# A two-layer block with routed experts: a memset, waited for, behind each indirect row transfer of the Linear stage

## The chip, the core and the metric

The kernel runs on one core of a Trainium2 chip. The core has five engines that run their own instruction queues and meet only at semaphores: TensorE (PE in the profile; PEld is its weight load), VectorE (DVE), ScalarE (ACT), GpSimd (POOL) and SyncE (SP). Sixteen DMA engines move data between HBM and the on-chip memory SBUF. TensorE's clock is granted at one of two levels, 2.4 or 1.2 GHz; the profile shows it as a share of the higher one. The metric is the device time of one execution in microseconds (us).

## What is computed

The reference is a block of two layers on x of shape 4 x 1024 x 128 (4096 tokens of 128 values), all float32. The change lies in the second layer, between its linear attention and its routed experts:

```python
    x = L0_attn_x
    xn = _layernorm(x)
    s = _L0_attn_ref(xn, ...)        # differential attention, causal softmax
    g = _silu(_L0_ffn_ref(xn, ...))  # feed-forward with FP4-rounded operands
    x = x + s * g
    xn = _layernorm(x)
    s = _L1_attn_ref(xn, ...)        # linear attention, no softmax
    g = _silu(_L1_ffn_ref(xn, ...))  # 2 of 8 experts per token
    x = x + s * g

    # _L1_ffn_ref, for each token x:
    probs = jax.nn.softmax(x @ wg.T)
    topk_w, topk_idx = jax.lax.top_k(probs, 2)       # then normalised to sum 1
    y = jnp.einsum('tei,ehi->teh', silu(x @ w1[e]) * (x @ w3[e]), w2)
    out = jnp.einsum('te,teh->th', expert_w, y)
```

## The kernel before

The program is a row of stages, each closed by a barrier of all engines: setup, projection, attention (with the first feed-forward beside it), Linear, Expert. A stage is a `with phase(...)` block (L79): it ends when every engine has run out its queue, GpSimd's last instruction there being a DRAIN.

**Linear stage** (`linear_phase`, L964 on). The work runs over four batches `u` of 1024 tokens (8 tiles of 128). For each batch VectorE normalises the first layer's heads, TensorE projects them, VectorE multiplies by the gate (`gate`, which writes `linear_gated`), and GpSimd adds that into `x` (`add_x`, L1252). VectorE then makes the statistics and the normalised rows (`stat`, `norm`), TensorE the router's logits and the linear attention. The order on each engine is written out by hand in its function `turn(u, ...)`, which `run` calls for u = 0 to 3.

**Routing.** Tokens are routed in two sets of two batches, so 16 tiles a set. Each token goes to two experts. Its row of 129 values (128 and a mark) lies twice in SBUF, in `rows[0]` and its copy `rows[1]`, which SyncE makes. When a set's choices are known, VectorE computes for each row the slot in the HBM tensor `slots` that it belongs to (`place_pairs`, into `slot_index`). GpSimd then sends the rows there with indirect DMAs: `scatter_rows` (L956) issues one transfer for each tile t and choice c, 128 rows each, 32 a set. Of the 64 in all, 38 are issued in the Linear stage, and this is their order on GpSimd:

- in `turn(1)`: `add_x(2)`, then `scatter(0, NOW)`: 8 transfers, as soon as the first set's slots are known;
- in `turn(2)`: `add_x(3)`, then `scatter(NOW, 2 * TS)`: 24 transfers, the rest of set 0;
- behind the turns: once set 1's slots are known, 6 transfers (`SOON` = 3 tiles); then GpSimd waits for the landing of all 38.

SyncE waits for the landing of the first 32 and then loads the first slots (`load_tiles`, L949). The other 26 transfers are issued in the Expert stage.

**Expert stage** (`expert_phase`). It walks over 13 bodies of 6 slots of 128 rows each. For a slot TensorE multiplies by the weights of its expert, ScalarE and VectorE apply the gate, and GpSimd sends the result rows to their token's place with an indirect DMA (`send`, L1621 to L1626): it copies three goals (L1621), waits for that copy, raises a semaphore (L1625), and issues the transfer (L1626).

In the names of the trace: `slots<-rows,slot_index` is a transfer of `scatter_rows`, `x<-x,linear_gated` is `add_x`, `expert_goal_now<-expert_goal` the copy of goals, `attn_out<-linear_ps_b` ScalarE's copy of the linear attention's result.

Of the kernel before, what the change touches and what calls it, by code (L numbers as in the profile page):

```python
# [2 lines left out]

# [13 lines left out]
P = 128  # L19
# [26 lines left out]
SOON = 3  # L46
# [905 lines left out]
def scatter_rows(pool, m, rows, scattered):  # L952

    for t, c in rows:
        g, j = divmod(t, SET * T // P)
        pool.indirect_dma_start(m.slots, bass.IndirectOffsetOnAxis(m.slot_index[g][c][:, j:j + 1], 0),  # L956
                                m.rows[c][:, t * ROW:(t + 1) * ROW], None).then_inc(scattered, 16)


def linear_phase(nc, io, m):  # L960
# [3 lines left out]
    with phase(nc, "linear") as (sb, bank, sem), ExitStack() as ctx:  # L964
# [17 lines left out]
        LG, SG, TS = TB * EXPERTS, SET * TB * EXPERTS, SET * TB  # L982
# [8 lines left out]
        count, n_tiles, lead, first, end = (sb(n, c) for n, c in (  # L991
            ("count", EXPERTS), ("expert_tiles", EXPERTS), ("lead", EXPERTS * EXPERTS), ("first_tile", EXPERTS),
            ("end_tile", EXPERTS)))
# [10 lines left out]
            "stat_made", "mom_made", "sdev_made", "rstd_made"))  # L1004
        normed, x_turned, xt_kept = ([sem(f"{n}{h}") for h in range(2)] for n in ("normed", "x_turned", "xt_kept"))
        row_copied = sem("row_copied")
        row_marked, x_loaded, soon_scattered = sem("row_marked"), sem("x_loaded"), sem("soon_scattered")
        const_made, logits_made, hot_made, rank_made = (sem(n) for n in (
            "const_made", "logits_made", "hot_made", "rank_made"))
        route = [sem(f"route{i}") for i in range(ROUTE_STEPS)]  # L1010
        index_made, scatter_go, scattered, words_made = (sem(n) for n in (
            "index_made", "scatter_go", "scattered", "words_made"))
# [17 lines left out]
        def run(eng, turn):  # L1030

            for u in range(BATCH):
                turn(u, heads=u + 2 < BATCH, tokens=u + 1 < BATCH, result=u >= 1)
# [7 lines left out]
        @block.sync  # L1045
        def _(sp):
            sp.dma_start(m.wg, io["wg_laid"]).then_inc(wg_loaded, 16)
            sp.dma_start(m.w13, io["w13_laid"]).then_inc(w_loaded, 16)
            sp.dma_start(m.w2, io["w2_laid"]).then_inc(w_loaded, 16)
            rows = [m.rows[c].rearrange("p (t c) -> p t c", c=ROW) for c in range(2)]  # L1050
            for u in range(BATCH):

                for h in range(2):
                    sp.wait_ge(normed[h], u + 1)
                once(sp, row_copied, 16 * u)
                sp.dma_start(rows[1][:, u * TB:(u + 1) * TB, 0:C],
                             rows[0][:, u * TB:(u + 1) * TB, 0:C]).then_inc(row_copied, 16)
            sp.wait_ge(row_copied, 16 * BATCH)
            sp.wait_ge(w_loaded, 32)

            sp.wait_ge(scattered, 16 * 2 * TS)
            for i in range(2):
                load_tiles(sp, m, 0, i).then_inc(x_loaded, 16)
            sp.wait_ge(x_loaded, 16 * 2)
# [183 lines left out]
        @block.gpsimd  # L1248
        def _(pool):
            def add_x(u):  # L1250
                pool.wait_ge(gated, u + 1)
                nc.gpsimd.tensor_tensor(batch(m.x, u), batch(m.x, u), prod, ALU.add).then_inc(x1_made, 1)  # L1252

            def scatter(n, end):

                pool.wait_ge(row_copied, 16 * SET)
                pool.wait_ge(index_made, 1)
                pool.sem_inc(scatter_go, 1)
                scatter_rows(pool, m, [(t, c) for t in range(TS) for c in range(2)][n:end], scattered)


            for c in range(2):
                nc.gpsimd.iota(m.rows[c].bitcast(U32).rearrange("p (t c) -> p t c", c=ROW)[:, :, C], pattern=[[2 * P, TILES]],
                               base=SPARE + c * P, channel_multiplier=1).then_inc(row_marked, 1)

            nc.gpsimd.memset(before, 1.0).then_inc(const_made, 1)
            nc.gpsimd.memset(earlier, 1.0).then_inc(const_made, 1)
            nc.gpsimd.iota(tile_no.rearrange("p (j e) -> p j e", e=EXPERTS), pattern=[[1, SLOTS], [0, EXPERTS]], base=0,
                           channel_multiplier=0)
            pool.wait_ge(const_made, 3)  # L1270
            nc.gpsimd.affine_select(out=before, in_=before, compare_op=ALU.is_ge, fill=0.0, base=-1,
                                    pattern=[[1, P]], channel_multiplier=-1).then_inc(const_made, 1)
            grid8 = earlier.rearrange("p (a b) -> p a b", b=EXPERTS)
            nc.gpsimd.affine_select(out=grid8, in_=grid8, compare_op=ALU.is_ge, fill=0.0, base=-1,
                                    pattern=[[1, EXPERTS], [-1, EXPERTS]], channel_multiplier=0).then_inc(const_made, 1)
            def turn(u, heads=True, tokens=True, result=True):
                if tokens:
                    add_x(u + 1)

                if u == SET - 1:  # L1280
                    scatter(0, NOW)
                if u == SET:
                    scatter(NOW, 2 * TS)

            add_x(0)
            pool.wait_ge(row_marked, 2)
            run(pool, turn)

            pool.wait_ge(row_copied, 16 * BATCH)
            pool.wait_ge(index_made, SETS)  # L1290
            pool.sem_inc(scatter_go, 1)
            scatter_rows(pool, m, [(t, c) for t in range(TS, TS + SOON) for c in range(2)], soon_scattered)
            pool.wait_ge(scattered, 16 * 2 * TS)
            pool.wait_ge(soon_scattered, 16 * 2 * SOON)

# [588 lines left out]
def build(nc, io, out):  # L1884
    with ExitStack() as ctx:
# [29 lines left out]
        m.x_pairs = [sb(f"x_pairs{i}", TRIO * ROW) for i in range(2)]  # L1915
        m.body_experts = sb("body_experts", BODIES, U32)
        linear_phase(nc, io, m)
        expert_phase(nc, io, out, m)

# [44 lines left out]
```

## Time and profile before

| | |
|---|---|
| time, median of 3 runs | 838.6 us (837.8 to 839.22) |
| the profiled execution | 837.49 us, its span 835.8 us |
| busy in the span | PE 642.7 us, DVE 587.8, ACT 488.0, POOL 367.9 |
| mean granted clock of TensorE | 0.875 |
| Linear stage | from 492.4 us to 626.5 us |
| Expert stage | from 626.5 us to the end |
| indirect transfers of rows | 64, busy 62.0 us, mean 968 ns |
| indirect transfers of results | 78, busy 76.2 us, mean 977 ns |

The span runs from the first to the last instruction of the core; 1.7 us of the execution lie around it. Busy time is that of an engine's own instructions. The time in which a DMA moves its bytes is not part of it: a DMA issued by GpSimd shows the time in which GpSimd writes its descriptors. A row of the timeline gives start, duration, engine, line, operation and tiles, and in brackets the idle time of the engine before it, with what ended it; "issue" there means that nothing in the profile released it.

### The profile page before, as it was taken

What the parts mean: (1) busy time and instruction counts of PE and PEld (TensorE: products, weight loads), DVE (VectorE), ACT (ScalarE), POOL (GpSimd) and SP (SyncE); (2) the same over time, 40 slices, a digit from 0 to 9 for tenths busy, and PEclk for the clock granted to TensorE, in tenths of its full rate; (3) what the DMA queues carried; (4) which work ended last, traced back from release to release, by engine and by line L of the source; (5) the groups of instructions that cost most, each with busy time, mean ns of one, the idle gap of its engine ahead of it and who ended that gap; (6) DMA issues with size and microseconds to landing.
All of it is one profiled execution on the core that took longest, in us unless ns stands there. A gap on an engine that the chain in (4) does not pass through costs nothing. (4 is left out here: it accounts for less than half of the span.)

```text
span 835.8 us, 14515 instructions
## 1 busy us (share of the span) xinstructions
PE 642.7 (77%) x4401; PEld 335.8 (40%) x4402; DVE 587.8 (70%) x1444; ACT 488.0 (58%) x832; POOL 367.9 (44%) x522
## 2 busy tenths in 40 slices
PE   2457555999999999999999945787849878998820
PEld 1234332333333333333333324575635545564510
DVE  3899995778787887878787745877635444577734
ACT  2366775889888888888888911243315333444431
POOL 0224433444444444444444311115755777666643
PEclk9777765999999999999999965888769998999965
DMA  5100006940000000000000031001222222243341
GB/s 135 57 26 13 25 1 124 140 87 27 25 25 25 25 25 25 25 25 25 25 25 3 1 130 47 26 23 33 80 57 67 80 66 72 75 122 100 94 133 50
DMA packets 52979, 45.33 MB, mean 54 GB/s; under 512 B 5936, under 2 KB 47216, under 8 KB 52688
## 3 DMA queue, kind: packets, MB, share of 16 engines
q1 hardware_dynamic: 45600, 34.97, 16.7%
q0 software_dynamic: 4544, 9.35, 3.3%
q10 hardware_dynamic: 2800, 0.58, 0.3%
q8 instruction: 17, 0.28, 0.1%
q14 instruction: 18, 0.15, 0.1%
HBM read 15.72 MB, written 16.59 MB: 39 GB/s over the span
## 5 line engine op out<-in xcount | busy, mean ns | idle before, releaser
L728 ACT ACTIVATE attend_prob<-attend_ring 128x1024 f32<-128x1024 f32 (+1 forms) x320 | 281.1, 943 | 25.0 <-PE attend_ring L854 22.0
L677 POOL TENSOR_SCALAR_AFFINE_SELECT attend_prob<-attend_prob 128x256 f32<-128x256 f32 x256 | 125.7, 516 | 141.6 <-ACT attend_prob L728 139.9
L874 PE MATMUL attend_ps_o<-attend_prob,attend_v_slot 128*32 128x512 f32 (+3 forms) x1536 | 158.5, 501 | 0.0
L1626 POOL DMA_INDIRECT expert_outputs<-expert_y_out,expert_goal_now x78 | 76.2, 977 | 51.7 <-POOL expert_goal_now L1621 20.2
L854 PE MATMUL attend_ring<-attend_qk_slot 32*128 32x512 f16 (+3 forms) x768 | 83.2, 335 | 11.4 <-ACT attend_prob L728 5.1
L1812 PE MATMUL expert_ps_h<-w,expert_x_t 128*128 x156 | 88.8, 653 | 0.5 <-ACT expert_x_t L1746 0.5
L1759 ACT ACTIVATE expert_tanh<-expert_ps_h 128x256 f32<-128x256 f32 x78 | 30.0, 385 | 93.7 <-PE expert_ps_h L1812 93.7
L956 POOL DMA_INDIRECT slots<-rows,slot_index x64 | 62.0, 968 | 36.2 <-issue 36.2
L854 PEld LDWEIGHTS attend_ring<-attend_qk_slot 32*128 32x128 f16 x768 | 23.1, 91 | 119.8 <-issue 64.7
L1834 PE MATMUL expert_ps_y<-w,expert_hidden_t 128*128 x312 | 53.2, 294 | 13.7 <-DVE expert_y_out L1684 12.5
L1668 DVE SCALAR_TENSOR_TENSOR expert_silu<-expert_tanh,expert_ps_h 128x256 f32<-128x256 f32 x78 | 32.6, 418 | 41.8 <-ACT expert_tanh L1759 41.7
L874 PEld LDWEIGHTS attend_ps_o<-attend_prob,attend_v_slot 128*32 128x32 f32 x1536 | 33.8, 109 | 44.0 <-issue 40.0
L1834 PEld LDWEIGHTS expert_ps_y<-w,expert_hidden_t 128*128 128x128 f32 x312 | 42.1, 196 | 21.4 <-issue 20.2
L395 POOL TENSOR_TENSOR project_parts_k<-project_rotated_k,project_parts_k 128x1024 f16<-128x1024 f32 x8 | 17.1, 2133 | 57.1 <-ACT project_parts_k L437 57.1
L474 PE MATMUL project_ps_qkv<-att_w,project_xn_t 128*128 128x384 f32 x64 | 33.8, 691 | 6.5 <-issue 3.7
L1684 DVE COPY expert_y_out<-expert_ps_y 128x128 f32<-128x128 f32 x78 | 22.2, 285 | 20.2 <-DMA expert_outputs<-expert_y_out,expert_goal_now 15.3
L685 POOL TENSOR_TENSOR attend_head_square<-v_all 128x512 f32 (+1 forms) x8 | 8.3, 1041 | 63.7 <-DVE v_all L757 63.7
L1823 PE MATMUL expert_ps_a<-ident,expert_hidden 128*128 128x128 f32 x156 | 30.7, 279 | 5.8 <-DVE expert_hidden L1671 5.7
L1671 DVE TENSOR_TENSOR expert_hidden<-expert_silu,expert_ps_h 128x256 f32<-128x256 f32 x78 | 32.8, 420 | 2.7
L463 PE MATMUL project_ps_turn<-ident,project_parts_q 128*128 128x128 f16 x128 | 16.6, 271 | 23.5 <-ACT qk_parts L406 22.9
L1750 ACT ACTIVATE expert_hidden_t<-expert_ps_a 128x256 f32<-128x256 f32 x78 | 30.3, 388 | 6.3 <-PE expert_ps_a L1823 6.1
L1252 POOL TENSOR_TENSOR x<-x,linear_gated 128x1024 f32<-128x1024 f32 x4 | 9.4, 2356 | 52.4 <-DVE linear_gated L1084 52.3
(238 smaller groups left out, 1301.2 us busy)
## 6 DMA issues: line engine op xcount, KB each, us to landing
attend_qk_slot<-qk_parts SPq DMA_DIRECT2D x16, 512.0 KB, 2.9
slots<-attend_zeros SPq DMA_DIRECT2D x26, 193.5 KB, 10.5
x_pairs<-slots SPq DMA_DIRECT2D x26, 193.5 KB, 2.6
expert_y_in<-expert_outputs SPq DMA_DIRECT2D x8, 512.0 KB, 4.5
xn_all<-project_xn SPq DMA_DIRECT2D x8, 256.0 KB, 2.3
w<-w_laid SPq DMA_DIRECT2D x1, 2048.0 KB, 7.7
rows<-rows SPq DMA_DIRECT2D x4, 512.0 KB, 3.7
out<-expert_result SPq DMA_DIRECT2D x8, 256.0 KB, 2.3
```

Of the source, the lines that this page charges most:

```text
L474: ins = nc.tensor.matmul(qkv4[:, j, 0:3 * C], xn_t[odd][:, j * P:(j + 1) * P], m.att_w[:, 0:3 * C], start=True, stop=True)
L677: ins = nc.gpsimd.affine_select(out=edge, in_=edge, compare_op=ALU.is_ge, fill=0.0, base=0, pattern=[[0, 2], [1, P]], channel_multiplier=-1)
L728: nc.scalar.activation(probs(k, pair)[:, :, 0:width], scores[:, :, 0:width], ACT.Exp, scale=HD ** -0.5).then_inc(exp_made[u][pair], 1)
L854: ins = nc.tensor.matmul(dst[:, s * QC + at:s * QC + at + cols], qk_slot[slot][rows, T + j * P:T + (j + 1) * P], qk_slot[slot][rows, qc * ...
L874: ins = nc.tensor.matmul(ps_o[RB * s:RB * (s + 1), off:QC], v4[slot][:, j, s], probs(k, s // 2)[:, s % 2, at:at + cols], start=j == 0, sto ...
L956: pool.indirect_dma_start(m.slots, bass.IndirectOffsetOnAxis(m.slot_index[g][c][:, j:j + 1], 0), m.rows[c][:, t * ROW:(t + 1) * ROW], None ...
L1626: pool.indirect_dma_start(m.outputs, bass.IndirectOffsetOnAxis(goal_now[i][:, j:j + 1], 0), y_out[i][:, j * P:(j + 1) * P], None).then_inc ...
L1668: nc.vector.scalar_tensor_tensor(out=silu[c], in0=th[c], scalar=1.0, in1=ps_h[c][:, 0:EI], op0=ALU.add, op1=ALU.mult).then_inc(silu_made[s ...
L1671: nc.vector.tensor_tensor(act_e[c], silu[c], ps_h[c][:, EI:2 * EI], ALU.mult).then_inc(a_made[s], 1)
L1812: nc.tensor.matmul(ps_h[s % 3], x_t[s % 3], m.w13[:, ds(expert * (2 * EI), 2 * EI)], start=True, stop=True).then_inc(h_made[s], 1)
L1823: ins = nc.tensor.transpose(ps_a[s % 2][:, c * P:(c + 1) * P], act_e[s % 3][:, c * P:(c + 1) * P], m.ident)
L1834: ins = nc.tensor.matmul(ps_y[:, 0:P], act_t[s % 2][:, c * P:(c + 1) * P], m.w2[:, ds(expert * EI + c * P, P)], start=c == 0, stop=c == 1)
```

## The change

A new function `scatter_spaced` takes the place of `scatter_rows` at its two calls in the Linear stage. It issues the same transfers in the same order, one by one, and behind each clears a scratch tile of 128x256 float32 (`idle`, read by nobody) and waits on GpSimd for that memset. The semaphore `idled` counts over all 38. The 26 transfers of the Expert stage still call `scatter_rows` itself.

```diff
+import itertools
@@ linear_phase
         row_copied = sem("row_copied")
+        idle, idled = sb("idle", 2 * P), sem("idled")
@@ its @block.gpsimd
+            gaps = itertools.count(1)
+
+            def scatter_spaced(rows, sent):
+
+                for one in rows:
+                    scatter_rows(pool, m, [one], sent)
+                    nc.gpsimd.memset(idle, 0.0).then_inc(idled, 1)
+                    pool.wait_ge(idled, next(gaps))
+
             def scatter(n, end):
 
                 pool.wait_ge(row_copied, 16 * SET)
                 pool.wait_ge(index_made, 1)
                 pool.sem_inc(scatter_go, 1)
-                scatter_rows(pool, m, [(t, c) for t in range(TS) for c in range(2)][n:end], scattered)
+                scatter_spaced([(t, c) for t in range(TS) for c in range(2)][n:end], scattered)
@@ behind the turns
             pool.wait_ge(row_copied, 16 * BATCH)
             pool.wait_ge(index_made, SETS)
             pool.sem_inc(scatter_go, 1)
-            scatter_rows(pool, m, [(t, c) for t in range(TS, TS + SOON) for c in range(2)], soon_scattered)
+            scatter_spaced([(t, c) for t in range(TS, TS + SOON) for c in range(2)], soon_scattered)
             pool.wait_ge(scattered, 16 * 2 * TS)
             pool.wait_ge(soon_scattered, 16 * 2 * SOON)
```

The lines of the new kernel are numbered one to eleven higher. Only GpSimd's queue has more instructions than before. First the place where the eighth transfer, the last `add_x` and the ninth transfer stand in it, before (waits and event instructions are not listed):

```order
L956 DMA slots<-rows,slot_index_0 9984x129
L956 DMA slots<-rows,slot_index_1 9984x129
L1252 TENSOR_TENSOR x<-x,linear_gated 128x1024
L956 DMA slots<-rows,slot_index_0 9984x129
L956 DMA slots<-rows,slot_index_1 9984x129
```

And the same place in GpSimd's queue with the change:

```order
L957 DMA slots<-rows,slot_index_0 9984x129
L1262 MEMSET linear_idle 128x256
L957 DMA slots<-rows,slot_index_1 9984x129
L1262 MEMSET linear_idle 128x256
L1254 TENSOR_TENSOR x<-x,linear_gated 128x1024
L957 DMA slots<-rows,slot_index_0 9984x129
L1262 MEMSET linear_idle 128x256
L957 DMA slots<-rows,slot_index_1 9984x129
```

A memset now stands between any two transfers, and one between the eighth transfer and `add_x`; behind `add_x` the next transfer follows as it did.

The second place is the end of the stage on GpSimd, from the last two transfers to the first instructions of the Expert stage, before:

```order
L956 DMA slots<-rows,slot_index_0 9984x129
L956 DMA slots<-rows,slot_index_1 9984x129
L964 UNCONDITIONAL_BRANCH
L95 ISA
L1614 UNCONDITIONAL_BRANCH
L1638 IOTA expert_spare_row 128x6
L956 DMA slots<-rows,slot_index_0 9984x129
```

And with the change:

```order
L957 DMA slots<-rows,slot_index_0 9984x129
L1262 MEMSET linear_idle 128x256
L957 DMA slots<-rows,slot_index_1 9984x129
L1262 MEMSET linear_idle 128x256
L965 UNCONDITIONAL_BRANCH
L96 ISA
L1625 UNCONDITIONAL_BRANCH
L1649 IOTA expert_spare_row 128x6
L957 DMA slots<-rows,slot_index_0 9984x129
```

The last memset stands between the last transfer and the close of the stage; what follows in the Expert stage has the order that it had.

## Rows read from the trace of the kernel before

**Rows 1.** The page's first line.
```profile
span 835.8 us, 14515 instructions
```

**Rows 2.** Groups of GpSimd, 569 to 621: count | busy, mean ns | idle before, releaser.
```profile
L956 POOL DMA_INDIRECT slots<-rows,slot_index x38 | 37.0, 974 | 27.7 <-issue 27.7
```

**Rows 3.** Timeline of GpSimd, 565 to 620: start us, duration us, line, operation.
```profile
569.87 1.17 POOL L956 DMA_INDIRECT slots<-rows,slot_index  x1 [16.59 <-issue]
...
578.93 0.96 POOL L956 DMA_INDIRECT slots<-rows,slot_index  x1 [0.31 <-issue]
579.92 2.37 POOL L1252 TENSOR_TENSOR x<-x,linear_gated 128x1024 f32<-128x1024 f32 x1
582.45 0.98 POOL L956 DMA_INDIRECT slots<-rows,slot_index  x1 [0.17 <-issue]
...
611.84 0.96 POOL L956 DMA_INDIRECT slots<-rows,slot_index  x1 [0.31 <-issue]
...
619.44 0.96 POOL L956 DMA_INDIRECT slots<-rows,slot_index  x1 [0.30 <-issue]
```

**Rows 4.** Timeline of all engines, 609 to 640.
```profile
614.27 21.11 SPq L949 DMA_DIRECT2D x_pairs<-slots  x4
...
620.43 1.02 ACT L1338 ACTIVATE attn_out<-linear_ps_b 128x1024 f32<-128x1024 f32 x1 [3.87 <-PE linear_ps_b L1457]
...
626.54 0.14 POOL L1638 IOTA expert_spare_row<- 128x6 uint32 x1 [6.14 <-POOLq L96]
...
627.57 0.98 POOL L956 DMA_INDIRECT slots<-rows,slot_index  x1 [0.89 <-issue]
```

**Rows 5.** Lines L964 and L1500, closing instructions: duration ns min/median/max, start.
```profile
L964 POOLq COMPARE_BRANCH  x1: 38/38/38, 621.9 to 621.9; - x1
L964 POOLq DRAIN  x1: 3162/3162/3162, 622.1 to 622.1; - x1
...
L1500 POOLq DRAIN  x1: 9880/9880/9880, 824.5 to 824.5; - x1
```

**Rows 6.** Memsets of GpSimd: two groups, then the timeline of 132 to 136.
```profile
L701 POOL MEMSET attend_v_slot<- 128x1024 f32 x2 | 1.9, 968 | 0.0
...
L1266 POOL MEMSET linear_tokens_before<- 128x128 f32 x1 | 0.2, 200 | 0.0
...
132.98 1.88 POOL L701 MEMSET attend_v_slot<- 128x1024 f32 x2
134.91 0.21 POOL L704 MEMSET attend_v_slot<- 128x32 f32 x2
135.19 0.87 POOL L666 COPY attend_v_slot<-v_all 128x256 f32<-128x256 f32 x1
```

**Rows 7.** The chain of waits, 640 to 652: start us, us, what.
```profile
642.65 0.96 POOL slots L956
...
643.61 0.21 POOL expert_goal_now L1621
...
643.85 0.04 POOLq L1625
643.89 0.56 issue
644.44 0.02 POOLq L1625
644.46 0.19 issue
644.65 0.38 POOL expert_outputs L1626
```

**Rows 8.** The chain of waits, 634 to 637.3, behind the event instruction of L1625.
```profile
636.46 0.76 issue
```

**Rows 9.** A stretch: us busy by engine, then TensorE's clock, DMA share, GB/s.
```profile
628.50:630.00 1.50, 1.50 (x4) 0.61 (x3) 0.79 (x4) 0.69 (x3) 1.00 (x2) 0.50 0.18 55
```

**Rows 10.** Timeline of 757 to 761.
```profile
758.40 0.59 POOL L1621 COPY expert_goal_now<-expert_goal 128x3 uint32 x1
```

## The prediction

> **What bounds the kernel now.** The page was read first, for the span [rows 1], then the stretch in which the change works, the Linear stage. The reader is to see three things there.
>
> GpSimd issues 38 indirect transfers in this stage, between 569.87 and 620.4 us, and its idle time between them is put down to no other engine [rows 2]. They run in three lots [rows 3]: eight; then the addition into `x` for the last batch; then 24; then, with no gap of their own, the six of `SOON`. Back to back they start every 1.265 us: 0.96 us of work and 0.30 us of idle ahead of the next. The addition starts at 579.92, 0.03 us behind the eighth transfer. So it was waiting for its turn on GpSimd and for nothing else, and whatever stretches the eight moves it, and with it the statistics of the last batch on VectorE and all that hangs on them.
>
> The last transfer starts at 619.44. A transfer lands some 2.4 us after its start: SyncE, which waits for the 32 of set 0, loads slots at 614.27, and the 32nd started at 611.84 [rows 3, 4]. Hence the last lands at about 621.84, and GpSimd's closing branch stands at 621.9. ScalarE's last copy ends at 620.43 + 1.02 = 621.45 [rows 4]. GpSimd is therefore last by 0.4 us. Then comes its DRAIN, 3.16 us, the barriers, and at 626.54 the Expert stage [rows 4, 5]. GpSimd's queue sets the end of the Linear stage, and nobody can enter the next one before it.
>
> **What the change adds.** Behind each of the 38 transfers stand a memset of 128x256 float32 and a wait for it, ahead of the next instruction of the same queue. Nothing is removed. The copies that other engines make, the order on them and the 26 later transfers in the Expert stage stay as they are.
>
> *The memset.* The trace has 128 columns at 0.20 us and 1024 at 0.97 [rows 6], so 0.77 / 896 = 0.86 ns a column; 256 columns come to 0.20 + 128 x 0.00086 = 0.31 us. Behind a transfer an ordinary instruction starts at once: the copy at 643.61 follows the transfer of 642.65 + 0.96 without a gap [rows 7]. So the 0.31 us lie bare.
>
> *The wait.* GpSimd's queue must see the memset's semaphore before the next transfer. Between ordinary instructions of GpSimd such a wait on itself is cheap: 134.91 follows the memsets that end at 134.86, and the copy at 135.19 the two that end at 135.12 [rows 6]. Ahead of an indirect transfer it isn't, and that is the term which decides. After the little copy of goals (643.61 + 0.20) comes the event instruction that waits for it (0.04), then 0.56 us until the sequencer has reached the next event instruction, then 0.19 until the transfer starts, at 644.65: 0.84 us from the copy's end to the transfer [rows 7]. The same 0.76 us stand behind a wait on VectorE [rows 8]. I read this as work of the sequencer on each indirect transfer, 0.56 us, plus 0.19 to its start. Back to back it hides under the transfer before (0.96 us), which leaves the 0.30. A wait for the memset ahead of it lays it bare. In the change this wait stands on the transfer itself and not on an event instruction, so I take 0.84 - 0.04 = 0.80 us. The bounds: 0.76 [rows 8] from below if the sequencer's part still follows the wait, 0.89 from above (the first transfer of the Expert stage, behind an instruction that it does not even wait for [rows 4]).
>
> Per gap: 0.31 + 0.80 - 0.30 = 0.81 us more; the transfers would start every 2.07 us (0.96 + 0.31 + 0.80).
>
> *How many gaps.* 7 in the first lot, 23 in the second, 5 in the last: 35 x 0.805 = 28.2 us. Between the second lot and the last the wait falls together with two others on an event instruction, so the full 0.84 counts: 0.31 + 0.84 - 0.30 = 0.85. Ahead of the addition the memset and a plain wait of 0.05 come in and the 0.03 goes: 0.33. Behind the addition nothing changes, since its 2.37 us cover the sequencer's part (0.17 idle at 582.45 [rows 3]). The last memset and its wait lie under the 2.4 us of the last transfer's landing, at no cost; without that cover they would cost 0.4. Sum: 28.2 + 0.85 + 0.33 = **29.4 us**, all on the queue that ends the stage.
>
> *What else moves.* The addition starts 7 x 0.805 + 0.33 = 6.0 us later, and its followers on VectorE, TensorE and ScalarE too; the last copy of ScalarE would end at 627.4, but GpSimd's last transfer lands at 651.2. So this delay has 23 us of cover and costs nothing. SyncE's loads of slots begin at 614.27 + 6.0 + 23 x 0.805 = 638.8 and are done before 651. TensorE stands idle longer, from some 626 to 656. Its granted clock is at the lower level, 1.2 GHz (0.50), when the Expert stage begins, and still at 628.5 to 630 [rows 9]. It can't begin colder; if it stayed down 3 us longer, that would cost up to 1.5 us, which only the range gets. The DRAIN of 3.16 us follows 38 transfers; the one at the end of the kernel, 9.88 us, of which 8.6 lie behind GpSimd's last addition, follows 104 [rows 5]. Both are 0.083 us a transfer, so I leave it at 3.16. Should spacing let that work be done earlier, 3.2 us come off: the low bound. From VectorE the memsets can be held up on their way: the copy of three goals, 0.20 us as a rule, took 0.59 beside two-input work of VectorE [rows 7, 10]. At 0.38 us for four of them that is 1.5 us, the rest of the high bound.
>
> **The sum against the times.** The profiled execution took 837.5 us with a span of 835.8; the median of the runs is 838.6. Nothing outside the span changes. 838.6 + 29.4 = 868.0 us.
>
> **Rivals.**
> 1. *The sequencer's part is done before the wait.* If the queue works on the transfer while the memset runs, and only its last step waits, the 0.56 us stay hidden, and a transfer starts 0.17 us (as behind the addition) to 0.33 us behind the memset. Per gap that is 0.31 + 0.17 - 0.30 = 0.18 to 0.34, x 35 = 6.3 to 11.9, with the 1.2 of the two special places 846 to 852, the middle 849 us. For it: no row has an indirect transfer that carries a late wait itself. Against it: before 636.46 the sequencer sat behind a late event instruction with time for the next transfer's work, and did none of it [rows 8]. The Trainium skill, Perfetto Trace Analysis, section "DMA Instruction — SWDGE (GPSIMD)", draws these transfers with decode and push first, then the wait for semaphores in a queue behind the sequencer; by that rule the time would be this rival's, 849 us. No row here shows such a wait, and the nearest ones speak against it.
> 2. *The wait takes nothing.* Memset and wait fit into the 0.30 us of idle between transfers. Then only the two special places are left, 1.2 us: 839.8 us, within the noise. Against it: 0.31 us fill the gap by themselves, and a transfer's start has its own 0.17 us even under full cover.
> 3. *Faster.* The 0.96 us of a transfer hold a wait for earlier ones still in flight (two are, at 2.4 us to landing); spaced out, it falls away. This decides from the point where a transfer takes under 0.96 - 0.81 = 0.15 us; at zero it would give 838.6 - 35 x 0.155 + 1.2 = 834 us. Against it: after 2.37 us of other work, and after 0.89 us of idle, a transfer still took 0.98 [rows 3, 4].
> 4. *Much slower.* Most memsets are held up beside VectorE as in [rows 10]: 38 x 0.38 = 14 us more, 882 us. For the second half of the stretch there is hardly any VectorE work, so it would have to be another mechanism.
>
> **How the numbers follow.** The forecast has 80%, rival 1 10%, rival 2 3%, rival 3 2%, rival 4 and what else lies above 5%. The predicted time is the forecast's, 868.0. Its range: with a memset of 0.26 us (two of 0.968 take 1.88 together, so 0.05 of each lies under its neighbour [rows 6]) and a gap of 0.76, 35 x 0.72 + 1.0 = 26.2, and without the DRAIN 23.0: 861 us; with a gap of 0.89, 35 x 0.90 + 1.2 = 32.7, and 1.5 for VectorE or the clock: 873 us. That holds the 8 in 10, and rivals 1 to 4 stay outside. About 0.2% (1.7 us) is what a measurement of this kernel can tell from no change. Slower by more than that: 0.95; within: 0.03 (rival 2); faster: 0.02 (rival 3).
>
> **What the profile afterwards would show.** Transfers of the Linear stage every 2.07 us instead of 1.265, each with 0.96 of work; memsets of 0.31 right behind them; 0.80 us of idle ahead of each transfer (0.2 to 0.3 would be rival 1); the addition at 585.9; the last transfer at 648.8; DRAIN still 3.16; the Expert stage from 655.9, 29.4 later, and from there to the end the same 209.2 us. The forecast is wrong if the gap behind the memset is not 0.76 to 0.89, if the DRAIN shrinks, or if the Expert stage's own length moves.

## The result, and the profile after

| | before | with the change |
|---|---|---|
| median of 8 runs | 838.47 us (837.4 to 841.27) | 851.96 us (850.28 to 854.21) |
| profiled execution, its span | 837.49, 835.8 us | 851.99, 850.3 us |
| first transfer to first instruction of the Expert stage | 56.67 us | 68.24 us |
| Expert stage | 209.3 us | 210.0 us |

The ratio is 1.0158 (95% interval 1.0141 to 1.0176). The change makes the kernel slower, by 13.5 us where 29.4 were forecast, and the time lies outside the predicted range of 861 to 873 us. It lies at the upper edge of what rival 1 gave (846 to 852).

The profile after has 40 instructions more, 38 memsets among them. Page, first lines:

```profile
span 850.3 us, 14555 instructions
...
PE 647.3 (76%) x4401; PEld 339.9 (40%) x4402; DVE 588.6 (69%) x1444; ACT 487.8 (57%) x832; POOL 380.0 (45%) x560
```

The groups of GpSimd in 565 to 640 us (count | busy us, mean ns | idle before, with releasers), which answer to [rows 2]:

```profile
L957 POOL DMA_INDIRECT slots<-rows,slot_index x38 | 36.9, 972 | 27.3 <-issue 16.8 <-POOL linear_idle L1262 10.5
L1262 POOL MEMSET linear_idle<- 128x256 f32 x38 | 12.4, 326 | 0.0
L1254 POOL TENSOR_TENSOR x<-x,linear_gated 128x1024 f32<-128x1024 f32 x1 | 2.3, 2333 | 0.1
```

The 38 transfers take what they took. The memsets add 12.4 us of work. But the idle time ahead of the transfers is 27.3 us against 27.7 before (16.6 of it lie ahead of the first transfer in both): it only has another name. The timeline of GpSimd shows the rhythm (start us, duration us, then in brackets the idle time before, with what ended it). It answers to [rows 3]:

```profile
572.10 1.17 POOL L957 DMA_INDIRECT slots<-rows,slot_index  x1 [16.59 <-issue]
573.28 0.32 POOL L1262 MEMSET linear_idle<- 128x256 f32 x1
573.88 0.97 POOL L957 DMA_INDIRECT slots<-rows,slot_index  x1 [0.28 <-POOL linear_idle L1262]
574.85 0.33 POOL L1262 MEMSET linear_idle<- 128x256 f32 x1
575.45 0.97 POOL L957 DMA_INDIRECT slots<-rows,slot_index  x1 [0.28 <-POOL linear_idle L1262]
...
584.27 0.33 POOL L1262 MEMSET linear_idle<- 128x256 f32 x1
584.68 2.33 POOL L1254 TENSOR_TENSOR x<-x,linear_gated 128x1024 f32<-128x1024 f32 x1
587.17 0.99 POOL L957 DMA_INDIRECT slots<-rows,slot_index  x1 [0.16 <-issue]
...
624.28 0.33 POOL L1262 MEMSET linear_idle<- 128x256 f32 x1
625.45 0.97 POOL L957 DMA_INDIRECT slots<-rows,slot_index  x1 [0.84 <-POOL linear_idle L1262]
...
633.30 0.96 POOL L957 DMA_INDIRECT slots<-rows,slot_index  x1 [0.28 <-POOL linear_idle L1262]
634.26 0.33 POOL L1262 MEMSET linear_idle<- 128x256 f32 x1
640.34 0.13 POOL L1649 IOTA expert_spare_row<- 128x6 uint32 x1 [5.75 <-POOLq L97]
```

A transfer starts 0.28 us behind the memset that it waits for, not 0.80. From start to start it is 1.57 us (573.88 to 575.45) against 1.265, so 0.305 more for each gap. One place alone shows 0.84: the transfer at 625.45, ahead of which the wait for the memset falls together with two others, on an event instruction. (That is an instruction which only waits for semaphores and raises one; `sem_inc` makes it. It runs on GpSimd's sequencer, the part that reads the queue; the trace lists it as POOLq.)

With that the stage adds up: 35 gaps x 0.305 = 10.7; the place at 625.45, 0.33 + 0.84 - 0.30 = 0.87; ahead of and in the addition 0.34 (0.41 from the eighth memset's start to the addition's where there were 0.03, and 2.33 for the addition instead of 2.37). That is 11.9 us. One transfer of the kernel before took 1.24 us, 0.28 more than its neighbours, and no transfer does so here; 11.6 are left, and 68.24 - 56.67 is 11.6.

The stage's close, lines L965 and L1511 (duration ns min/median/max, start), which answer to [rows 5]:

```profile
L965 ACTq DRAIN  x1: 1054/1054/1054, 626.7 to 626.7; - x1
...
L965 POOLq COMPARE_BRANCH  x1: 38/38/38, 635.7 to 635.7; - x1
L965 POOLq DRAIN  x1: 3167/3167/3167, 635.9 to 635.9; - x1
...
L1511 POOLq DRAIN  x1: 9882/9882/9882, 839.0 to 839.0; - x1
```

GpSimd is last here by 8 us: ScalarE is through at 627.7 and GpSimd's branch stands at 635.7, 2.4 us behind the start of the last transfer. The DRAIN has its old length. TensorE begins the Expert stage at 1.2 GHz, as it did in [rows 9]; the same 1.5 us of that stage, by engine, then clock, DMA share and GB/s:

```profile
642.30:643.80 1.50, 1.50 (x4) 0.61 (x3) 0.83 (x3) 0.69 (x3) 0.96 (x1) 0.50 0.18 55
```

The profiled execution is 14.5 us longer than the one before. 11.6 lie in this stage and 0.7 in the Expert stage. The other 2.2 lie ahead of the first transfer (572.10 against 569.87), where the change touches nothing.

### The profile page after: what moved, and what is told of

It is laid out like the page before. It is cut to its first block and busy times, and to the rows that moved or that the text cites. A ratio compares the mean times of both kernels' runs of the same rounds, so it can differ in the third digit from the quotient of the medians.

```text
span 850.3 us, 14555 instructions
## 1 busy us (share of the span) xinstructions
PE 647.3 (76%) x4401; PEld 339.9 (40%) x4402; DVE 588.6 (69%) x1444; ACT 487.8 (57%) x832; POOL 380.0 (45%) x560
## 5 line engine op out<-in xcount | busy, mean ns | idle before, releaser
L475 PE MATMUL project_ps_qkv<-att_w,project_xn_t 128*128 128x384 f32 x64 | 36.4, 737 | 6.5 <-issue 3.7
L686 POOL TENSOR_TENSOR attend_head_square<-v_all 128x512 f32 (+1 forms) x8 | 8.3, 1041 | 63.6 <-DVE v_all L758 63.6
L1814 PE MATMUL expert_ps_x<-ident,x_pairs 128*128 128x128 f32 x78 | 22.6, 293 | 15.8 <-PEq L97 13.7
```

Source lines behind the costliest of these rows:

```text
L475: ins = nc.tensor.matmul(qkv4[:, j, 0:3 * C], xn_t[odd][:, j * P:(j + 1) * P], m.att_w[:, 0:3 * C], start=True, stop=True)
```

## The experiments

The theory after the result: **GpSimd's sequencer spends some 0.56 us on each indirect transfer. It does this before the transfer's own wait ends, but it can't begin before the wait of an event instruction in front of the transfer ends.** A late wait is one that is not yet fulfilled when the engine comes to it. On the transfer itself it then costs nothing to speak of, and the change costs its memsets. Rivals: the wait is what costs and the memset rides along; a late wait costs 0.28 us wherever it stands; only a part of the gaps is on the path; the tile's place in memory or some other side of the edit costs 2 us.

All runs of the spaced transfers and their controls side by side. "Idle" is the time ahead of a transfer, "stage" runs from the first transfer of the Linear stage to the Expert stage's first instruction (the IOTA of GpSimd). Each median stands beside the median of the kernel before on the same chip.

| kernel | memset, idle | stage | Expert stage | median, before | ratio (95%) |
|---|---|---|---|---|---|
| before | -, 0.30 | 56.7 | 209.3 | | |
| the change | 0.33, 0.28 | 68.2 | 210.0 | 852.0, 838.5 | 1.0158 (1.0141 to 1.0176) |
| the same, again | 0.33, 0.28 | 68.3 | 210.4 | 853.3, 840.6 | 1.0148 (1.0124 to 1.0172) |
| wait on an event | 0.33, 0.82 | 87.3 | 211.0 | 871.2, 841.2 | 1.0357 (1.0341 to 1.0372) |
| early wait | 0.33, 0.165 | 63.6 | 210.2 | 847.2, 841.2 | 1.0064 (1.0049 to 1.0079) |
| 1024 columns | 0.97, 0.28 | 91.9 | 210.1 | 875.6, 841.2 | 1.0402 (1.0381 to 1.0423) |
| no memset, no wait | -, 0.30 | 56.3 | 210.5 | 841.6, 841.2 | 0.9999 (0.9988 to 1.0010) |
| one column, no wait | 0.12, 0.19 | 56.5 | 212.2 | 840.4, 840.6 | 0.9999 (0.9983 to 1.0014) |

**The wait on an event instruction.**

```diff
                     nc.gpsimd.memset(idle, 0.0).then_inc(idled, 1)
                     pool.wait_ge(idled, next(gaps))
+                    pool.sem_inc(idle_seen, 1)
```

> The changed kernel, with one event instruction more behind each wait for the memset, so that the wait stands on the event instruction and no longer on the next transfer (on the addition's side it makes next to no difference). Theory (GpSimd's sequencer spends some 0.56 us on each indirect transfer, ahead of that transfer's own wait but not ahead of an event instruction's wait): the idle time ahead of each transfer rises from 0.28 us to the 0.84 that the one place of this form (625.45) shows already; 35 gaps x 0.56 = 19.6 us more than the changed kernel, 852.0 + 19.6 = 871.6 us; by the prediction's 0.80 us instead of 0.84, 870. Rival (a wait on a memset costs 0.28 us wherever it stands, and the 0.84 at 625.45 comes from the two other waits that meet there): 852 to 854 us.

Its timeline of GpSimd:

```profile
573.27 0.96 POOL L957 DMA_INDIRECT slots<-rows,slot_index  x1 [0.83 <-POOL linear_idle L1262]
574.24 0.33 POOL L1262 MEMSET linear_idle<- 128x256 f32 x1
575.38 0.96 POOL L957 DMA_INDIRECT slots<-rows,slot_index  x1 [0.81 <-POOL linear_idle L1262]
576.35 0.33 POOL L1262 MEMSET linear_idle<- 128x256 f32 x1
```

The same wait, moved from the transfer to an event instruction of 17 ns in front of it, makes every gap 0.54 us longer. The stage is 19.0 us longer than with the change (19.6 expected). The median, 871.2 us where 871.6 were expected, fits in part by luck: the kernel before took 841.2 us on this chip and not 838.5, and over it these are 30.0 us where 33.1 were expected. This kernel is in effect the one that the prediction described: 0.81 us forecast a gap, 0.82 + 0.33 - 0.30 = 0.85 measured, and 29.4 us in all against 30.0. The rival with 852 to 854 us is out.

**The wait made early.** Four parts of a tile of 1024 columns in turn, each wait for the memset three places back (the wider tile is left out here):

```diff
-                    nc.gpsimd.memset(idle, 0.0).then_inc(idled, 1)
-                    pool.wait_ge(idled, next(gaps))
+                    k = next(gaps)
+                    at = 2 * P * (k % 4)
+                    nc.gpsimd.memset(idle[:, at:at + 2 * P], 0.0).then_inc(idled, 1)
+                    if k > 3:
+                        pool.wait_ge(idled, k - 3)
```

> The changed kernel with four scratch tiles in turn, and a wait for the memset three places earlier in place of the newest, so that no transfer waits for anything that is still running; the memsets are the same. Theory (the memset's own time is the cost, and the wait takes nothing beyond the start of a transfer): 0.17 to 0.30 us of idle ahead of each transfer, 0.33 of memset; 852.0, and down to 852.0 - 35 x 0.11 = 848.1 us if a transfer starts after 0.17 us as behind the addition. Rival (the wait is the cost, and a memset without it would fit into the 0.30 us of idle that were there): 839 to 841 us.

Its timeline of GpSimd:

```profile
599.09 0.96 POOL L957 DMA_INDIRECT slots<-rows,slot_index  x1 [0.17 <-POOL linear_idle L1264]
600.05 0.34 POOL L1264 MEMSET linear_idle<- 128x256 f32 x1
600.55 0.96 POOL L957 DMA_INDIRECT slots<-rows,slot_index  x1 [0.17 <-POOL linear_idle L1264]
...
621.10 0.96 POOL L957 DMA_INDIRECT slots<-rows,slot_index  x1 [0.17 <-issue]
```

The profile still names the memset as releaser, but 0.165 us is also what a transfer needs behind the addition, where it waits for nothing. So a late wait on the transfer costs 0.28 - 0.165 = 0.11 us, some 4 us over 35 gaps. The transfer at 621.10 is the first of the last six; in the change it had 0.84 us ahead of it, and here 0.17 with the same event instruction in front. So an event instruction costs nothing by itself, only its late wait does. The stage is 4.6 us shorter than with the change. The rest is the memsets' own time: 0.33 + 0.165 - 0.30 = 0.195 a gap, 6.8 us; the stage is 6.95 us longer than before, the median 6.0. The rival by which the memset fits into the old gap (839 to 841 us) is out for 256 columns. The theory's "the wait takes nothing" was a little too round.

**A wider memset.**

```diff
-        idle, idled = sb("idle", 2 * P), sem("idled")
+        idle, idled = sb("idle", 8 * P), sem("idled")
```

> The changed kernel with a scratch tile of 1024 columns instead of 256. Theory (every gap of GpSimd's queue is on the path, and costs the memset's own time): memsets of 0.98 us instead of 0.326, idle ahead of each transfer still 0.28 us, 36 x 0.65 = 23.5 us more, plus 0.65 ahead of the addition: 852.0 + 24.1 = 876 us. Rival (the memset runs beside the sequencer's 0.56 us, so that only what exceeds it counts): a longer memset leaves 0.17 us of idle, and 872 us. Rival (only a part of the gaps lies on the path): 865 us or less.

Its timeline of GpSimd:

```profile
600.71 0.97 POOL L957 DMA_INDIRECT slots<-rows,slot_index  x1 [0.28 <-POOL linear_idle L1262]
601.68 0.97 POOL L1262 MEMSET linear_idle<- 128x1024 f32 x1
602.92 0.96 POOL L957 DMA_INDIRECT slots<-rows,slot_index  x1 [0.28 <-POOL linear_idle L1262]
```

The idle time stays 0.28 and the stage grows by 23.7 us over the change (24.1 expected). All gaps lie on the path, those ahead of the addition too, which starts some 8 us later than before without anything behind it being felt. The rival with 0.17 us of idle is out too: a memset three times as long leaves the same gap, so with the 0.33 us memset nothing of the 0.56 was left bare.

**The tile without memsets.** The new function then issues the transfers one by one and does nothing else; tile and semaphore stay.

```diff
                 for one in rows:
                     scatter_rows(pool, m, [one], sent)
-                    nc.gpsimd.memset(idle, 0.0).then_inc(idled, 1)
-                    pool.wait_ge(idled, next(gaps))
```

> The kernel before, with the scratch tile and its semaphore allocated and the transfers issued through the new function one by one, but no memset and no wait. It tells how much of the difference of 13.5 us is not in the gaps: they account for 11.6 us, and the changed kernel's profile shows the first transfer of the Linear stage 2.2 us later than the kernel before, ahead of anything that the change touches. Theory (that is noise from one execution to another): 838.5 us, ratio 1.000. Rival (the tile's place in memory shifts what lies behind it, or the program's length does): 840 to 841 us.

```profile
601.44 0.96 POOL L957 DMA_INDIRECT slots<-rows,slot_index  x1 [0.30 <-issue]
602.71 0.96 POOL L957 DMA_INDIRECT slots<-rows,slot_index  x1 [0.30 <-issue]
```

Its timeline of GpSimd is that of the kernel before, and so is its time. Neither the tile nor the form of the code costs anything.

**The change once more.**

> The changed kernel once more, on another chip. From the first transfer of the Linear stage to the Expert stage its profile took 68.24 us and that of the kernel before 56.67, so 11.6 us are accounted for; the medians differ by 13.5. Theory (the rest is spread between executions): a difference of 11 to 13 us, ratio 1.013 to 1.0155. Rival (something beside the gaps costs 2 us, and the control without memsets lacks it): 13.5 us again, ratio 1.016.

12.7 us over the kernel before, 11.6 of them in the stage again. Over all kernels with memsets the medians stand 2 us above to 1 us below what their stages account for (13.5 and 12.7 for 11.6, 30.0 for 30.6, 6.0 for 7.0, 34.4 for 35.2). So a fixed sum of 2 us beside the gaps is not seen. One thing stays open. With the memsets of 256 or more columns the first transfer starts at 570.9 to 572.9 us in all five profiles; in the nine others it starts at 568.7 to 572.3. No run tells whether that is chance.

**The shortest memset.** One column, each memset to a column of its own, no wait between transfers (left out here: the tile is 38 columns wide, and one wait for all the memsets stands behind the last):

```diff
-                    nc.gpsimd.memset(idle, 0.0).then_inc(idled, 1)
-                    pool.wait_ge(idled, next(gaps))
+                    k = next(gaps)
+                    nc.gpsimd.memset(idle[:, k - 1:k], 0.0).then_inc(idled, 1)
```

> The changed kernel with memsets of one column each, every one to a column of its own, and without waits between transfers. Back to back a transfer starts 0.30 us behind the end of the one before; behind a memset that it does not wait for only 0.165. Theory (the 0.165 us hold behind any ordinary instruction, since the sequencer's 0.56 us lie under 0.96 of work): 0.96 + 0.06 to 0.10 of memset + 0.165 = 1.19 to 1.23 us from start to start against 1.265, so 35 gaps take 1.4 to 2.7 us off GpSimd's queue; but ScalarE's last copy ends 0.4 us ahead of GpSimd's last landing, so the stage and the kernel gain 0.4 us at most: 0 to 0.4 us less than before, ratio 0.9995 to 1.000. Rival (a short memset does not cover the sequencer's work, or every instruction adds a start of its own): transfers every 1.3 us or more, and 1 us or more over before.

Its timeline of GpSimd:

```profile
600.51 0.96 POOL L957 DMA_INDIRECT slots<-rows,slot_index  x1 [0.19 <-issue]
601.47 0.12 POOL L1263 MEMSET linear_idle<- 128x1 f32 x1
601.78 0.96 POOL L957 DMA_INDIRECT slots<-rows,slot_index  x1 [0.19 <-issue]
```

The time is as expected, its reason is not: transfers start every 1.265 us, as back to back, where 1.19 to 1.23 were expected. The memset fills a part of the 0.30 us and shortens nothing. So, as far as memsets of 0.12 and 0.33 us show, the gap between two transfers is the larger of 0.30 us and memset + 0.165; what sets the 0.30 was not found.

**The other way round: to take the 0.56 us out.** The kernel before has this pattern itself, ahead of the first transfer of every three in the Expert stage [rows 7]. The wait for the copy of goals is put on the transfer in all sends outside loops, which are the ten sends (of three transfers each) of bodies 0 to 4 and the four of the last two bodies (`late` is true there; inside the loops the order is the old one):

```diff
-                pool.wait_ge(goal_set[i], b + 1)
+                late = isinstance(b, int)
+                if not late:
+                    pool.wait_ge(goal_set[i], b + 1)
                 for j in range(TRIO):
                     pool.wait_ge(y_kept[TRIO * i + j], b + 1)
                     pool.sem_inc(send_go, 1)
+                    if late and j == 0:
+                        pool.wait_ge(goal_set[i], b + 1)
```

> The kernel before with one thing exchanged, for the sends of the Expert stage that stand outside loops (the ten of the first five bodies and those of the last ones): the event instruction ahead of the first transfer of three waits for the result rows alone, and the wait for the little copy of goals stands on the transfer itself. Before, 0.84 us lie between that copy and the transfer (0.56 of them between two event instructions). Theory (the sequencer's 0.56 us run ahead of a transfer's own wait): the gap becomes 0.28 us, the ten early sends are 5.6 us shorter, and since GpSimd works without idle time from 640 to 700 us, most of that is gained: 833 to 836 us where the kernel before has 838.5, ratio 0.993 to 0.997. Rival (the 0.56 us belong to the first transfer behind any ordinary instruction and its wait): 0.84 us of idle still, ratio 1.000. Rival (another engine is next behind GpSimd): the gap falls to 0.28, but ratio 0.999 to 1.000.

Its timeline of GpSimd:

```profile
643.66 0.96 POOL L956 DMA_INDIRECT slots<-rows,slot_index  x1 [0.30 <-issue]
644.62 0.19 POOL L1621 COPY expert_goal_now<-expert_goal 128x3 uint32<-128x3 uint32 x1
645.09 0.98 POOL L1630 DMA_INDIRECT expert_outputs<-expert_y_out,expert_goal_now  x1 [0.28 <-POOL expert_goal_now L1621]
```

0.28 us where [rows 7] had 0.84, with another instruction ahead, on another semaphore. The median is 835.04 us against 840.61, ratio 0.9937 (0.9912 to 0.9961), and the Expert stage takes 204.2 us instead of 209.3. Ten early sends at 0.56 us were to give 5.6 us. The first of them waits for VectorE's rows anyway, 4.5 us before and 4.6 here; in the other nine the gap falls, and 9 x 0.56 = 5.0 us is what the stage gains. A pure exchange of two waits does it.

With the other waits on the transfers too:

```diff
                 for j in range(TRIO):
+                    if late and j:
+                        pool.sem_inc(send_go, 1)
                     pool.wait_ge(y_kept[TRIO * i + j], b + 1)
-                    pool.sem_inc(send_go, 1)
+                    if not (late and j):
+                        pool.sem_inc(send_go, 1)
```

> As the run before it, and in the same sends the second and third transfer carry the wait for their result rows themselves too, behind an event instruction that waits for nothing. Where GpSimd has work without a break nothing changes (0.30 us ahead of these transfers in both). Where it waits for VectorE's copy of the rows, the transfer should start 0.28 us behind that instead of some 0.76 to 0.81. Theory: never slower than the run before it, 0 to 1 us less. Rival (the late wait of a transfer costs as much as that of an event instruction): the same time as that run.

833.0 us, ratio 0.9914 (0.9892 to 0.9936). The intervals of the two overlap, so that this is better than the exchange alone is not shown.

> The run with all waits on the sends themselves once more, beside the two that follow. Theory: ratio 0.991 again, and in the profile an Expert stage of 204 to 205 us against 209.3 before. Rival (its first result owed something to its executions): ratio 0.994 as with the wait for the goals alone.

834.07 us against 840.91, ratio 0.9916 (0.9903 to 0.9929), with an Expert stage of 203.4 us (204 to 205 expected): the gain of 0.8% stands.

**All sends.** First GpSimd's two loops written out, with no wait moved (the second loop, left out here, in the same way):

```diff
-            with pool.Fori(EARLY, READY) as b:
+            for b in range(EARLY, READY):
```

> The kernel before with GpSimd's two loops over bodies written out, so that all 78 sends stand outside loops; no wait is moved. It is the control for the next run. Theory: the loop's own instructions (0.05 us of register work ahead of each copy) cost next to nothing, since GpSimd is behind others in most of that part: ratio 0.998 to 1.000. Rival (the longer program costs time to load): 1.001 or more.

840.2 us, ratio 0.9994 (0.9981 to 1.0008): nothing, as expected. Then with both edits:

> The loops written out as in the run before this one, and in all 26 groups of sends the waits stand on the transfers themselves. Twelve more groups get rid of 0.56 us ahead of their first transfer, 6.7 us in all, in a part in which the transfers wait for VectorE or for the copy. Theory: part of that is on the path, 1 to 4 us below the run with the ten early groups alone, 829 to 832 us, ratio 0.987 to 0.990. Rival (TensorE and VectorE set the pace from 708 us on, and GpSimd only follows): the same ratio as that run, 0.991.

833.61 us, ratio 0.9916 (0.9903 to 0.9929), as with the sends outside loops alone: the rival holds. What GpSimd waited for ahead of its sends, from 625 us on (us in total, times, longest), shows why. In the kernel before:

```profile
POOL expert_outputs L1626 <- POOL expert_goal_now L1621: 20.2, 24, 0.9
POOL expert_outputs L1626 <- issue: 16.6, 46, 0.7
POOL expert_outputs L1626 <- DVE expert_y_out L1684: 14.8, 8, 4.5
```

With all waits on the transfers outside loops (the second run of it):

```profile
POOL expert_outputs L1633 <- DVE expert_y_out L1691: 16.4, 10, 4.6
POOL expert_outputs L1633 <- issue: 15.9, 45, 0.7
POOL expert_outputs L1633 <- POOL expert_goal_now L1621: 13.8, 23, 0.9
```

With the loops written out as well:

```profile
POOL expert_outputs L1633 <- DVE expert_y_out L1691: 30.3, 29, 4.6
POOL expert_outputs L1633 <- issue: 9.8, 32, 0.3
...
POOL expert_outputs L1633 <- POOL expert_goal_now L1621: 4.8, 17, 0.3
```

The three rows sum to 51.6, 46.1 and 44.9 us. The first step takes 5.5 us out. In the second no gap of 0.84 us behind a copy is left, 15.1 us go from the last two rows, and the row with VectorE's result rows grows by 13.9 us (in part only by name, since the transfers in the loops now carry that wait themselves): GpSimd asks earlier and gets them hardly earlier. A gap is worth something only in the stretch in which GpSimd is the one waited for, and that is about the ten early sends. Best version of the study: all waits on the transfers in the sends outside loops, 833 to 834 us.

**The DRAIN.**

```diff
-SOON = 3
+SOON = 6
```

> The kernel before with 12 in place of 6 transfers of the second set in the Linear stage, and 6 fewer in the Expert stage. It measures the DRAIN of GpSimd that closes the Linear stage, which the prediction put at 0.083 us for each indirect transfer ahead of it: 38 transfers gave 3.16 us. Theory: 44 transfers give 44 x 0.083 = 3.66 us. Rival (the DRAIN has one length, whatever stands ahead of it): 3.16 us. The stage is 6 x 1.265 + 0.5 = 8.1 us longer, the Expert stage up to 7.6 us shorter while GpSimd is what it waits for: 0.5 to 4 us more than before.

Line L964 of it:

```profile
L964 POOLq DRAIN  x1: 3652/3652/3652, 630.3 to 630.3; - x1
```

3.65 us behind 44 transfers: 0.083 each. The six more transfers add 0.49 us, 0.08 each. At the kernel's end 98 transfers follow instead of 104, and that DRAIN falls from 9.88 to 9.39 us. The stage is 8.2 us longer, the Expert stage 7.6 shorter, and the time is 840.72 against 840.91, ratio 0.9991 (0.9978 to 1.0005), a little better than the 0.5 to 4 us more that were expected.

## Why the prediction was wrong

*The step that failed* is the wait: "I take 0.84 - 0.04 = 0.80 us", between bounds of 0.76 and 0.89. It measured 0.28. All else in "per gap" stood within 0.02 us, so the sum was too high by 35 x 0.52 = 18 us of the 29.4. What the rows behind it show is right: 0.56 us lie bare where an event instruction carries the wait, at 625.45 and in the run with such an instruction in every gap. What they could not show was a transfer that carries a late wait itself. I saw that difference and took 0.04 us off for it, the event instruction's own time; it moves the 0.56. The low bound, "if the sequencer's part still follows the wait", was no bound from below but the same reading once more. That three rows agreed ([rows 4, 7, 8]) was no evidence for the new case: two of them have the wait on an event instruction, and in the third GpSimd has just come through the barrier of a stage. The upper bound from that third row was no fixed price either: the same place has 0.57 us in the profile after, where it had 0.89; why is open.

One row of the trace before spoke for the other reading and was overlooked. It is the event instruction between the 24 transfers and the last six:

```profile
L1291 POOLq EVENT_SEMAPHORE  x1: 14791/14791/14791, 597.4 to 597.4; - x1
```

GpSimd's sequencer came to it at 597.4 us and stood in it for 14.8 us, until VectorE's slots of the second set were there. The twelve transfers that stand ahead of it in the queue start at 597.65 to 611.84, all in that time. So the sequencer was done with twelve transfers before they ran, and a transfer's part on the sequencer need not follow what the engine is doing. In the run with early waits it came to the same place at 618.1, 3 us ahead of the transfer; with the change the wait for the memset holds it back until the memset has ended:

```profile
L1302 POOLq EVENT_SEMAPHORE  x1: 43/43/43, 624.6 to 624.6; - x1
```

That the 0.56 us are the sequencer's work on a transfer is my reading of these rows; what the runs show directly is where the time falls.

*Rival 1* had the mechanism and its price, 0.17 to 0.33 us; the runs give 0.28, and 0.165 without a late wait. It got 10%. The Trainium skill, Perfetto Trace Analysis, section "DMA Instruction — SWDGE (GPSIMD)", puts the wait in a queue behind the sequencer's decode and push; its section "Sequencer-only Instruction (DRAIN, etc)" lets the sequencer itself stand in the semaphore wait and fetch the next instruction only afterwards. Taken together they fit what the runs show: 0.28 us with the wait on the transfer and 0.82 with it on an event instruction. My argument against rival 1 ("the sequencer sat behind a late event instruction with time for the next transfer's work, and did none of it") was a case of the second rule, held against the first.

*The memset* was forecast at 0.31 us and took 0.326; all 38 lie between 0.320 and 0.328, so that rival 4, with memsets held up beside VectorE, had nothing to it. That it lies bare was right: it starts within 0.02 us of the transfer's end, and nothing of it is saved in the 0.28 us behind it.

*The number of gaps and the special places* were right. 35 gaps of one length; 0.84 us at the join; 0.34 at the addition against 0.33; 0.16 behind it against 0.17. The last memset, under the last transfer's landing, cost nothing: from the last transfer to the Expert stage 7.04 us against 7.10.

*The cover* was right, with smaller numbers. ScalarE's last copy ends 8 us ahead of GpSimd. In the run with 1024 columns, where the addition is held back by 8 memsets of 0.97 us, the stage is still longer by its gaps alone.

*The DRAIN* stays, as forecast, and its 0.083 us a transfer, read from two rows, held for a third number of transfers. The low bound, by which spacing would shorten it, is out: it has 3.17 us also in the run with 1024 columns, whose stage is 35 us longer. It does not measure transfers alone: stages without an indirect transfer end in a DRAIN of 0.5 to 2.3 us on GpSimd.

*The Expert stage* was to keep its length: 210.0 and 210.4 us against 209.3, where the control without memsets has 210.5 too. *The clock* begins at 1.2 GHz in both, as said.

*Rival 2* (nothing) is wrong for 256 columns and right for one column. *Rival 3* (transfers get cheaper when spaced) is out: mean 972 ns against 974.

## What to carry to other kernels

On GpSimd an indirect transfer should carry its late wait itself, and whatever raises a semaphore or gathers several waits should stand ahead with the waits that are long fulfilled; in this kernel exchanging two waits took 0.56 us off each such place and 0.6% off the whole, 0.8 to 0.9% with the waits for the result rows on the transfers too. Work put between two such transfers costs what it is longer than about 0.13 us, by my estimate (0.30 of gap less the 0.165 that a transfer needs to start), and some 0.11 us more if the transfer waits for it. Before a measured gap is used as a price, look which instruction carries the wait in the row it comes from, and in the new code; and take such a gap out only where its engine is the one waited for.

## What was not expected of the hardware

- The place of a wait, not the wait, decides: 0.28 us on the transfer, 0.82 on an event instruction of 17 ns ahead of it, 0.165 if it is fulfilled early.
- Back to back, indirect transfers start every 1.265 us, and a memset of 0.12 us between them changes nothing, though a transfer can start 0.165 us behind a longer one. Something holds the next transfer until 0.30 us after the last; what it is was not found.
- The sequencer of GpSimd was twelve transfers ahead of the one that ran (597.4 us in the trace before), until an event instruction stopped it.
- GpSimd's DRAIN grows by some 0.08 us with every indirect transfer ahead of it: 3.16 and 3.65 us behind 38 and 44, 9.39 and 9.88 us behind 98 and 104.
